# Last normalisation split between ScalarE and VectorE, a share of the gated update on GpSimd, and a new order of work

## What was changed

The scaling of the last normalisation moves from VectorE to ScalarE for the first four of the five steps. For these GpSimd also computes minus the mean (from the statistics) and the product of it with the inverse deviation, as ScalarE applies a scale and a bias. The last step (block 3 of b) keeps the VectorE form. The old state's share of the mix, `(z' + 3) * x3`, one VectorE instruction before, becomes an addition and a multiplication on GpSimd, in all five steps. At the passage from layer 2 to layer 3, the transposes of x3, their copies, the split in high and low parts and the first convolution run for each graph, each graph in a bank of its own, where before one instruction handled both. For the shared bank, `space` now waits for both graphs' `hc`. The lists of calls of all four engines are in a new order from the first layer on; the bias products, the added self loops, the rounding of the weights and the gate products all move.

```diff
-                self.shift = own("shift", [P, 4, tiles])
+                self.shift = own("shift", [P, 3, tiles])
+                self.minus_mean3, self.shift3 = own("minus_mean3", [P, blocks]), own("shift3", [P, blocks])
...
+        ON_VECTOR = (b, 3, 4)
...
-                sp.wait_ge(sem("out_rows"), blocks * p.k + hi)
+                if (p, lo, hi) == ON_VECTOR:
+                    sp.wait_ge(sem("out_rows"), hi - lo)
+                else:
+                    sp.wait_ge(sem("scaled_rows"), blocks * p.k + hi)
...
             def rsqrt3(p, lo, hi):
-                pool.wait_ge(sem("var3"), step(p, lo, hi))
+                count = step(p, lo, hi)
+                if (p, lo, hi) != ON_VECTOR:
+                    pool.wait_ge(sem("stats3"), count)
+                    pool.tensor_scalar(p.minus_mean3[:, lo:hi], p.stats[:, 3, lo:hi, 0], -1.0, None, ALU.mult)\
+                        .then_inc(sem("minus_mean3"), 1)
+                pool.wait_ge(sem("var3"), count)
                 pool.tensor_tensor(p.rstd[:, 3, lo:hi], p.var_eps[:, 3, lo:hi], minus_half[:, 0:hi - lo], ALU.pow)\
                     .then_inc(sem("rstd3"), 1)
+                if (p, lo, hi) != ON_VECTOR:
+                    pool.wait_ge(sem("minus_mean3"), count)
+                    pool.wait_ge(sem("rstd3"), count)
+                    pool.tensor_tensor(p.shift3[:, lo:hi], p.minus_mean3[:, lo:hi], p.rstd[:, 3, lo:hi], ALU.mult)\
+                        .then_inc(sem("shift3"), 1)
+
+            def old_share(p, lo, hi):
+
+                count = step(p, lo, hi)
+                pool.wait_ge(sem("gates"), count)
+                pool.tensor_scalar(p.x_share[:, lo:hi, :], p.gates[:, lo:hi, P:2 * P], 3.0, None, ALU.add)\
+                    .then_inc(sem("z_three"), 1)
+                pool.wait_ge(sem("z_three"), count)
+                pool.tensor_tensor(p.x_share[:, lo:hi, :], p.x_share[:, lo:hi, :], p.x3[:, lo:hi, :], ALU.mult)\
+                    .then_inc(sem("x_share"), 1)
...
+            old_share(a, 0, 2)
+            old_share(a, 2, 4)
             rsqrt3(a, 0, 2)
+            old_share(b, 0, 2)
             rsqrt3(a, 2, 4)
+            old_share(b, 2, 3)
+            old_share(b, 3, 4)
             rsqrt3(b, 0, 2)
             rsqrt3(b, 2, 3)
             rsqrt3(b, 3, 4)
...
-            def high_x3(p):
-                act.wait_ge(sem("x3t_ps"), p.n)
-                act.activation(p.x3h[:, :], p.bank[:, 0, :], ACT.Copy).then_inc(sem("x3_high"), 1)
-
-            def copy_x3t(p):
-
-                act.wait_ge(sem("x3_parts"), p.n)
-                act.activation(p.x3t, p.bank[:, 0, :], ACT.Copy).then_inc(sem("x3t"), 1)
-
-            def hidden_conv(p):
-
-                act.wait_ge(sem("conv1"), p.n)
-                if p.k == 0:
+            def high_x3(p, g):
+                act.wait_ge(sem("x3t_ps"), 2 * p.k + g + 1)
+                act.activation(p.x3h[:, graph(g)], p.bank[:, g, 0:nodes], ACT.Copy).then_inc(sem("x3_high"), 1)
+
+            def copy_x3t(p, g):
+
+                act.wait_ge(sem("x3_parts"), 2 * p.k + g + 1)
+                act.activation(p.x3t[:, graph(g)], p.bank[:, g, 0:nodes], ACT.Copy).then_inc(sem("x3t"), 1)
+
+            def hidden_conv(p, g):
+
+                act.wait_ge(sem("conv1"), 2 * p.k + g + 1)
+                if p.k == 0 and g == 0:
                     act.wait_ge(sem("vectors"), 1)
                 act.wait_ge(sem("zero_edges"), p.n)
                 inner = slice(pad // 2, pad // 2 + half)
-                act.activation(p.hc[:, :, inner, :], by_parity(p.bank[:, 2, :]),
+                act.activation(p.hc[:, g, inner, :], p.bank[:, 2 + g, 0:nodes].rearrange("p (n r) -> p n r", r=2),
                                ACT.Relu, bias=bn_shift[:, 0:1], scale=bn_scale[:, 0:1]).then_inc(sem("hc"), 1)
...
+            def norm3(p, lo, hi):
+                act.wait_ge(sem("shift3"), step(p, lo, hi))
+                for i in range(lo, hi):
+                    act.activation(p.out[:, i, :], p.y3[:, i, :], ACT.Identity, bias=p.shift3[:, i:i + 1],
+                                   scale=p.rstd[:, 3, i:i + 1]).then_inc(sem("scaled_rows"), 1)
+
...
             gate_tanh(b, 0, 2)
             gate_tanh(b, 2, 3)
             new_state(b, 0, 2)
+            new_state(b, 2, 3)
             gate_tanh(b, 3, 4)
-            new_state(b, 2, 3)
+            norm3(a, 0, 2)
             new_state(b, 3, 4)
+            norm3(a, 2, 4)
+            norm3(b, 0, 2)
+            norm3(b, 2, 3)
...
-            def low_x3(p):
-                low("x3_parts", p.x3l[:, :], p.bank[:, 0, :], p.x3h[:, :], p, "x3_high")
+            def low_x3(p, g):
+                dve.wait_ge(sem("x3_high"), 2 * p.k + g + 1)
+                dve.tensor_tensor(p.x3l[:, graph(g)], p.bank[:, g, 0:nodes], p.x3h[:, graph(g)].bitcast(F32), ALU.subtract)\
...
-            def old_share(p, lo, hi):
-
-                dve.wait_ge(sem("gates"), step(p, lo, hi))
-                dve.scalar_tensor_tensor(out=p.x_share[:, lo:hi, :], in0=p.gates[:, lo:hi, P:2 * P], scalar=3.0,
-                                         in1=p.x3[:, lo:hi, :], op0=ALU.add, op1=ALU.mult).then_inc(sem("x_share"), 1)
...
             reset_state(b, 0, 2)
-            old_share(b, 0, 2)
             before_new(b, 0, 2)
-            norm3(a, 2, 4)
-            old_share(b, 2, 3)
             reset_state(b, 2, 3)
+            before_new(b, 2, 3)
             new_share(b, 0, 2)
-            before_new(b, 2, 3)
+            new_share(b, 2, 3)
+            mix(b, 0, 2)
             reset_state(b, 3, 4)
-            mix(b, 0, 2)
+            statistics3(b, 0, 2)
+            mix(b, 2, 3)
             before_new(b, 3, 4)
-            new_share(b, 2, 3)
-            statistics3(b, 0, 2)
+            statistics3(b, 2, 3)
             new_share(b, 3, 4)
-            old_share(b, 3, 4)
-            mix(b, 2, 3)
             mix(b, 3, 4)
-            statistics3(b, 2, 3)
             statistics3(b, 3, 4)
-            norm3(b, 0, 2)
-            norm3(b, 2, 3)
             norm3(b, 3, 4)
...
-            def split(bank, w, high, low, start, stop, p, ready):
+            def split(bank, w, high, low, ready, count):
                 lo, hi = w * P, (w + 1) * P
-                pe.matmul(bank, w_hi[:, lo:hi], high, start=start, stop=False)
-                pe.matmul(bank, w_lo[:, lo:hi], high, start=False, stop=False)
-                pe.wait_ge(sem(ready), p.n)
-                return pe.matmul(bank, w_hi[:, lo:hi], low, start=False, stop=stop)
+                pe.matmul(bank, w_hi[:, lo:hi], high, start=True, stop=False, skip_group_check=True)
+                pe.matmul(bank, w_lo[:, lo:hi], high, start=False, stop=False, skip_group_check=True)
+                pe.wait_ge(sem(ready), count)
+                return pe.matmul(bank, w_hi[:, lo:hi], low, start=False, stop=True, skip_group_check=True)
...
-            def turn_x3(p):
-                for k in range(blocks):
-                    pe.wait_ge(sem(f"x3_g{k // tiles}"), tiles * p.k + k % tiles + 1)
-                    op = pe.transpose(block_of(p.bank[:, 0, :], k), p.x3[:, k, :], ident[:, :])
+            def turn_x3(p, g):
+                for t in range(tiles):
+                    pe.wait_ge(sem(f"x3_g{g}"), tiles * p.k + t + 1)
+                    op = pe.transpose(block_of(p.bank[:, g, :], t), p.x3[:, tiles * g + t, :], ident[:, :])
                 op.then_inc(sem("x3t_ps"), 1)
-            def conv1(p):
-                pe.wait_ge(sem("x3_high"), p.n)
-                if p.k == 0:
+            def conv1(p, g):
+                pe.wait_ge(sem("x3_high"), 2 * p.k + g + 1)
+                if p.k == 0 and g == 0:
                     pe.wait_ge(sem("w_parts"), split_until(0))
-                split(p.bank[:, 2, :], C1, p.x3h[:, :], p.x3l[:, :], True, True, p, "x3_parts").then_inc(sem("conv1"), 1)
+                split(p.bank[:, 2 + g, 0:nodes], C1, p.x3h[:, graph(g)], p.x3l[:, graph(g)], "x3_parts", 2 * p.k + g + 1)\
+                    .then_inc(sem("conv1"), 1)
             def space(p):
-                split(p.bank[:, 3, :], SE, p.x3h[:, :], p.x3l[:, :], True, True, p, "x3_parts").then_inc(sem("s_ps"), 1)
+
+                pe.wait_ge(sem("hc"), 2 * p.n)
+                split(p.bank[:, 3, :], SE, p.x3h[:, :], p.x3l[:, :], "x3_parts", 2 * p.n).then_inc(sem("s_ps"), 1)
             def messages(p):
+                pe.wait_ge(sem("x3t"), 2 * p.n)
                 add_bias(p.bank[:, 1, :], 2, 1, blocks)
                 if p.k == 0:
                     pe.wait_ge(sem("w_split_in0"), 16)
-                pe.wait_ge(sem("x3t"), p.n)
...
             scores(b, 1)
+            turn_expo(b, 0)
+            turn_x3(a, 0)
             attend(b, 0)
-            turn_x3(a)
+            turn_x3(a, 1)
             turn_expo(b, 1)
-            conv1(a)
+            conv1(a, 0)
+            conv1(a, 1)
             attend(b, 1)
             space(a)
             messages(a)
+            turn_x3(b, 0)
```

(177 more changed lines are left out.)

81 lines of the change are left out of this document (33 added, 48 removed).

## The program it belongs to

```python
def layernorm(x):
    m, v = mean(x, -1), var(x, -1)
    return (x - m) / sqrt(v + 1e-5)

def layer3(x, adj):                                   # after layers 0 to 2
    xc = transpose(x)                                 # channels, nodes
    h = relu(bn1(conv1d(xc, conv1_w)))                # one tap
    h = bn2(conv1d(h, conv2_w, pad=8))                # 17 taps
    x_conv = transpose(relu(h + xc))
    s = x @ w_se.T + b_se
    dist = sq(s)[:, None] + sq(s)[None, :] - 2 * s @ s.T
    msg = relu(x @ w_msg.T + b_msg)
    x_nmp = (exp(-dist) * adj) @ msg
    gi = concat(x_conv, x_nmp) @ w_ih.T + b_ih
    gh = x @ w_hh.T + b_hh
    r, z = sigmoid(gi_r + gh_r), sigmoid(gi_z + gh_z)
    n = tanh(gi_n + r * gh_n)
    return (1 - z) * n + z * x

x = layernorm(x + L0(x, adj))
x = layernorm(x + L1(x, adj))
x = layernorm(x + L2(x, nodemask, adj))
x = layernorm(x + layer3(x, adj))
```

## The kernel as it stood

| What | Value |
|---|---|
| Time, median of 3 runs | 93.83 us (93.35 to 93.93) |
| Profiled execution, its own time | 93.58 us |
| Its span on the slowest core (core 2) | 91.8 us |
| PE (TensorE) busy | 79.6 us, 87% |
| DVE (VectorE) busy | 63.9 us, 70% |
| ACT (ScalarE) busy | 53.2 us, 58% |
| POOL (GpSimd) busy | 51.8 us, 56% |
| Chain that ended last, by engine | PE 59%, DVE 12%, POOL 9%, DMA 7%, ACT 4%, issue 4% |

### One profiled run, no edit

How to read it: one execution, slowest core, us unless ns; L and a number is a source line. 1 busy time by engine, 2 the same in 40 slices (tenths; PEclk the granted TensorE clock), 3 DMA queues, 4 the chain that set the end, 5 groups by cost and what they waited for, 6 DMA issues and landing times.

```text
span 91.8 us, 1564 instructions; the slowest of 8 cores (91.0 to 91.8 us)
## 1 busy us (share of the span) xinstructions
PE 79.6 (87%) x517; PEld 72.3 (79%) x517; DVE 63.9 (70%) x200; ACT 53.2 (58%) x125; POOL 51.8 (56%) x93
## 2 busy tenths in 40 slices
PE   3996998999997999979999999999999999995000
PEld 3984887898994789748999999999999998994000
DVE  0825458979487868686997997035916978898990
ACT  4111573746877998998965789967026418634100
POOL 6996639788987898899998601980000020020350
PEclk9999999999999999999999999999999999999955
DMA  2789999982000000000000000000000001001003
GB/s 36 191 224 318 296 273 331 341 281 94 6 0 4 4 0 0 7 0 0 0 0 0 0 7 0 0 0 0 0 0 0 7 0 57 0 4 57 0 0 114
DMA packets 2460, 6.08 MB, mean 66 GB/s; under 512 B 274, under 2 KB 1042, under 8 KB 2324
## 3 DMA queue, kind: packets, MB, share of 16 engines
q1 hardware_dynamic: 2448, 5.98, 20.9%
q10 hardware_dynamic: 4, 0.01, 0.1%
HBM read 5.46 MB, written 0.52 MB: 65 GB/s over the span
## 4 chain that ended last, share of the span: by engine, by line
PE 59%; DVE 12%; POOL 9%; DMA 7%; ACT 4%; issue 4%; POOLq 1%; SPq 1%; DVEq 0%
PE bank L1301 20%; PE bank L1341 14%; DMA x_adjt<-in_x_adj_t 7%; POOL rstd L371 5%; PE bank L1129 4%; DVE bn L772 2%; PE bank L1249 2%; PE bank L1277 2%; PE bank L1190 2%; POOL var_eps L365 1%; PE bank L1258 1%; DVE room L783 1%; PE bank L1120 1%; PE bank L1123 1%; PE bank L1114 1%
## 5 line engine op out<-in xcount | busy, mean ns | idle before, releaser
L382 POOL TENSOR_TENSOR rstd<-var_eps,minus_half 128x2 f32<-128x2 f32 (+1 forms) x5 | 3.3, 668 | 24.2 <-DVE var_eps L976 24.1
L1301 PE MATMUL bank<-conv_h,w_hi 128*128 128x256 f32 x52 | 15.1, 291 | 0.0
L1301 PE MATMUL bank<-conv_l,w_hi 128*128 128x256 f32 x52 | 14.7, 283 | 0.0
L1301 PE MATMUL bank<-conv_h,w_lo 128*128 128x256 f32 x52 | 14.7, 283 | 0.0
L357 POOL TENSOR_TENSOR w_lo<-w_raw,w_hi 128x384 fp32r<-128x384 f32 (+1 forms) x13 | 13.1, 1033 | 0.0
L1301 PEld LDWEIGHTS bank<-conv_h,w_hi 128*128 128x128 f32 x52 | 9.9, 190 | 0.0
L1301 PEld LDWEIGHTS bank<-conv_h,w_lo 128*128 128x128 f32 x52 | 9.8, 189 | 0.1
L1301 PEld LDWEIGHTS bank<-conv_l,w_hi 128*128 128x128 f32 x52 | 9.8, 189 | 0.0
L371 POOL TENSOR_TENSOR rstd<-var_eps,minus_half 128x2 f32<-128x2 f32 x12 | 9.3, 776 | 0.5
L398 POOL TENSOR_TENSOR room<-room 96x512 f32<-96x512 f32 x4 | 5.6, 1403 | 5.2 <-ACT room L544 5.2
L594 ACT ACTIVATE room<-bank 128x512 f32<-128x512 f32 (+1 forms) x5 | 2.6, 512 | 6.9 <-PE bank L1341 6.9
(11 more groups left out here) (150 smaller groups left out, 248.8 us busy)
## 6 DMA issues: line engine op xcount, KB each, us to landing
x_adjt<-in_x_adj_t SPq DMA_DIRECT2D x4, 384.0 KB, 7.0
w_raw<-in_w_split SPq DMA_DIRECT2D x1, 1280.0 KB, 14.0
adj<-in_adj SPq DMA_DIRECT2D x2, 512.0 KB, 12.8
w_raw<-in_w_split SPq DMA_DIRECT2D x1, 576.0 KB, 15.7
mask<-in_mask SPq DMA_DIRECT2D x2, 256.0 KB, 12.0
out_x<-room SPq DMA_DIRECT2D x3, 128.0 KB, 1.7
w_all<-in_w_full SPq DMA_DIRECT2D x1, 320.0 KB, 8.2
out_x<-room SPq DMA_DIRECT2D x2, 64.0 KB, 1.8
```

The source lines that it names most:

```text
L1301: op = pe.matmul(out.rearrange("p (g n) -> p g n", g=2), block_of(wp, w), part[which][:, :, k:k + half], start=(at == 0 and n == 0 and gro ...
```

## Measured

New time over old: 1.0817, so slower.

The changed kernel takes 101.25 us (median of 4 runs, 101.11 to 101.95) against 93.88 us for the kernel before in the same comparison: a ratio of 1.0817, 95% interval 1.0754 to 1.0879. That is 7.4 us slower, outside the forecast range. Some executions take some per cent longer whatever the kernel, so ratios compare the undisturbed ones alone; of the kernel with both moves, further down, only one execution of four was such. In the profiled executions the median core's span went from 91.3 to 98.8 us.

What follows compares the result with a forecast made beforehand. The prediction took TensorE to bound the kernel from the start of layer 3 to its last gate product. It summed 93.83 - 0.45 (tail) - 0.4 (passage) = 93.0 us, with a range of 92.1 to 94.3.

Steps and rivals of the forecast that it cites:

- TensorE bounds the kernel from the start of layer 3.: Layer 3 to the last gate product: TensorE sets the time, busy for all of a 12 us stretch in the middle.
- Working per graph fills some 0.4 of 0.65 us idle at the passage to layer 3: Passage from layer 2: TensorE's columns stay the same and per-graph work fills some 0.4 of its 0.65 us idle.
- The tail gains 0.45 us.: After the last gate's tanh: last scaling ends 0.45 us earlier, 0.31 from the old share, 0.14 from separating two powers.
- the two short instructions ahead of the last power: Tail, step b 2-3: GpSimd gets two more short instructions just ahead of the last power; included in the 0.45 us layout.
- The cost of an old share on GpSimd: Tail: near 0.4 us for each of two passes over 128 columns, but ready before the new share.
- The strongest way to the other side.: Around the passage: new lists make TensorE wait 1.3 us, giving 94.7 us; slower by over 1% had chance 0.18.

Runs made afterwards that it cites:

- the kernel with both moves: The changed kernel with two of GpSimd's weight subtractions and VectorE's masked copy of pair a moved earlier: 97.21 us against 94.79 for the kernel before; no ratio given.

## Afterwards

### Why the prediction was wrong

**The main cause.** The sum of the forecast, 93.83 us less 0.45 for the tail and 0.4 for the passage to layer 3, had no term for what the new order of work costs; the kernel came out 7.4 us slower. The new order put VectorE's split of pair b's hidden rows beside a row of GpSimd instructions (two subtractions of weight parts between two products of factors). The two engines hold each other up: three VectorE instructions took 4.98 us where they had taken 1.16, TensorE stood 2.8 us for them, and on six of eight cores its granted clock then fell from 2.4 to 1.2 GHz. Moving only the two GpSimd subtractions, each about 1.0 us, to an earlier place, where GpSimd idled and TensorE did not wait for VectorE, brought the three instructions back to 0.30, 0.43 and 0.43 us, the wait to 0.3 us, the clock to full in that stretch, and the ratio to the kernel before from 1.082 to 1.032 (interval 1.018 to 1.046): some 5 of the 8 points.

**The clock.** Filling the wait with dummy products, with VectorE as late as ever, kept the clock up and brought the ratio to 1.062 (interval 1.052 to 1.073). So roughly 2 of those 5 points were the half clock and 3 the wait itself. In the changed kernel the stage from the split of a's rows to the last gate's tanh took 44.3 us on the two cores that kept the clock and 45.8 to 47.1 us on the six that did not, and the slowest core sets the time; with the two subtractions moved it took 41.85 us, so the wait itself cost 2.45 us.

**"TensorE bounds the kernel from the start of layer 3."** Right for the kernel before, and the step that failed as a premise for the new one. It was taken as a property of the stage; it was a property of the order. With both collisions removed, the masked copy's below included, the stretch from the split of a's rows to the last tanh still took 41.9 us where it had taken 41.2. The stretch ahead of it, up to the split, took 30.2 us in place of 28.7 in the changed kernel. Of these 1.5 us, 0.6 came back when the masked copy of a's adjacency was moved away from GpSimd's sums of the taps (2.88 back to 1.33 us), and 0.5 to 0.8 more when GpSimd's first part was in its old order as well (a scaling from 1.50 to 0.61 us, a masked copy from 2.34 to 1.35 us). The late masked copy also left TensorE a wait of 0.9 us behind it, and on two of the eight cores the granted clock then fell to 0.88 of full from 28 to 42 us; with the copy moved back that wait was gone (0.4 us at most at that line) and no core fell there.

**"Working per graph fills some 0.4 of 0.65 us idle at the passage to layer 3."** It filled almost nothing. In the 6 us ahead of the first cast of a's hidden rows TensorE stood idle 0.63 us in the kernel before and 0.61 us in the new order with both collisions removed, and from the scaling of x3 on VectorE to that cast 3.80 us passed, where before 3.87 did: 0.07 us won. No row stood behind the 0.4.

**"The tail gains 0.45 us."** Wrong in sign: 5.5 us became 6.0 us, with the new tail alone on the kernel before as well. The step that failed is the reading that an instruction taken from VectorE's list shortens the tail. In the new tail GpSimd has the chain: the old shares of blocks 2 and 3 of b, two passes each (0.54 + 0.46 us), stand ahead of its work on the statistics of blocks 0 and 1, and each step but the last then takes three instructions in place of one. With the new tail alone on the kernel before, the last variance was ready 4.27 us after the last gate's tanh, as early as before (4.35), but the last scaling ended 1.76 us behind it in place of 1.19, as GpSimd's last power started only 0.81 us after that variance. VectorE's new list also starts the last block's gated sum late (2.1 us after the tanh in place of 1.0), but the time of the last variance shows that this did not set the end. The forecast laid out the two short instructions ahead of the last power, and not the four passes ahead of those.

**The cost of an old share on GpSimd.** Forecast at near 0.4 us for each of two passes; measured 0.54 and 0.46 us. The size was a little low. That it would be ready before the new share held for the last block by 0.1 us (94.23 and 94.31); for block 2 of b it failed, as the old share ended at 93.19 us and the new share at 91.58, and VectorE's mix had to wait for it.

**"The strongest way to the other side."** The prediction named waits of TensorE and priced them at 1.3 us, 94.7 us in all, on the ground that ScalarE and GpSimd were nearly full. The kind was right, the mechanism not: neither engine's own busy time made the wait. What was missing was the price of two engines working at the same moment, and that of a wait long enough to bring the clock down. The trace of before showed the first: the cast of 128 x 270 took 0.29 us for pair b and, for pair a beside GpSimd's product of 46.26 to 47.85, 1.27 us:

```profile
46.74 1.27 DVE L879 CAST conv_h<-adj 128x270 fp32r<-128x270 f32 x1
```

### What to carry to other kernels

When an order of work changes, compare which VectorE and GpSimd instructions run at the same moment, not only how full each engine is: an instruction whose duration in one trace spans 0.3 to 1.3 us for one shape is the sign. Put GpSimd's bulk work where VectorE waits anyway or reads PSUM (the scalings that read PSUM took 0.73 us beside GpSimd's sums of the taps as beside its short instructions), and never a row of it beside a VectorE chain that TensorE needs next. A wait of TensorE can cost nearly double its length, since the clock may fall behind it (2.8 us of wait, and 1.5 to 2.8 us more on six cores); and moving work to an idle engine helps a tail only if that engine's own chain through it is shorter.

### What the runs showed of the hardware

- VectorE beside GpSimd: a cast of 0.30 us took 2.25 us, subtractions of 0.43 us took 1.23 and 1.50 us, each of these two ending 0.30 us behind a GpSimd instruction. It goes the other way too: GpSimd's two sums of the taps took 2.97 us together beside the masked copy and 2.50 us in the kernel before; with only that copy moved away they took 2.49 us.
- Not every GpSimd instruction does it. A scaling beside the fill of 1,024 columns took 1.50 us for two blocks; one that started 0.1 us after the fill of 544 columns (0.56 us) took 0.61 us, its undisturbed time. Why is open.
- The same wait of 2.8 us in the changed kernel left the clock at 2.4 GHz on two cores and took it to 1.2 GHz for some 6 us on core 3 (0.50 from 59 to 65 us). A fall can also come from shorter gaps: from 28 to 42 us, with no single wait of TensorE over 0.9 us, two cores of the changed kernel and five of the one with the two subtractions earlier stood at 0.88, and paid 0.8 to 0.9 us in the first stage; with the two subtractions earlier 0.6 us more followed in the middle one. With the masked copy moved away from the sums of the taps, the wait of 0.9 us was gone and none of 24 cores in three kernels fell there.
